# Transposing DMA in place of TensorE's transposes for the score operands of a hyperbolic transformer block, with a new order of the work on all engines

**Profiler page.** One profiled execution on the slowest core, in us unless ns is written; L12 is line 12 of the kernel. 1 busy time (PEld: TensorE's weight loads), 2 busy tenths in 40 slices (PEclk: granted clock), 3 DMA queues, 4 the chain that ended last, 5 costly groups with the idle time before them and its releaser, 6 DMA issues.

```text
span 827.7 us, 29731 instructions
## 1 busy us (share of the span) xinstructions
PE 691.9 (84%) x9393; PEld 514.0 (62%) x9393; DVE 715.3 (86%) x2231; ACT 580.6 (70%) x1627; POOL 355.9 (43%) x682
## 2 busy tenths in 40 slices
PE   5957999898999989999899999623778999889996
PEld 2746777777777777777777777511335555555555
DVE  3767899999999999999999999866988888888885
ACT  1125787777877777777778777633668888878874
POOL 1005555565555655555655556310233233233231
PEclk9969999999999999999999999955989999999999
DMA  9931111111112111111111110022343555455533
GB/s 325 358 83 61 39 54 58 57 55 46 51 57 57 57 45 52 55 57 57 49 50 53 57 57 21 24 68 65 86 116 109 136 153 145 127 136 154 143 100 102
DMA packets 51811, 73.99 MB, mean 89 GB/s; under 512 B 7081, under 2 KB 34609, under 8 KB 51762
## 3 DMA queue, kind: packets, MB, share of 16 engines
q1 hardware_dynamic: 49970, 70.55, 29.1%
q10 hardware_dynamic: 1792, 2.89, 1.0%
HBM read 64.24 MB, written 9.18 MB: 89 GB/s over the span
## 4 chain that ended last, share of the span: by engine, by line
issue 30%; PE 19%; DVE 19%; ACT 12%; DVEq 4%; DMA 3%; POOL 2%; SPq 1%; ACTq 0%; POOLq 0%
PE p_s L855 8%; ACT usq L635 5%; PE p_s L963 3%; ACT tT L630 3%; DVEq L50 2%; DMA mod_b<-mod_rows 2%; DVE qk L1237 2%; PE p_qkv L963 2%; DVE g_all L1196 1%; PE p_t L949 1%; DVE t L1145 1%; PE p_o L977 1%; PE p_o L976 1%; PE p_o L975 1%; DVE junk L1203 1%
## 5 line engine op out<-in xcount | busy, mean ns | idle before, releaser
L898 PE MATMUL p_qkv<-wqkv,tT 128*128 128x256 f32 x768 | 189.9, 385 | 2.0 <-DVE u L1161 2.0
L898 PEld LDWEIGHTS p_qkv<-wqkv,tT 128*128 128x128 f32 x768 | 136.4, 193 | 19.1 <-ACT tT L630 2.4
L477 POOL TENSOR_TENSOR qk<-qk 128x512 f16<-128x512 f32 x64 | 74.1, 1158 | 100.4 <-ACT qk L614 100.4
L619 ACT ACTIVATE qkT<-p_s 128x1024 f32<-128x1024 f32 x64 | 65.5, 1024 | 73.7 <-PE p_s L855 73.7
L855 PE MATMUL p_s<-ident,qk 128*128 128x128 f16 x1024 | 69.1, 221 | 32.7 <-DVE qk L1237 32.7
L912 PEld LDWEIGHTS p_o<-v,pT 64*64 64x64 f32 x4096 | 68.2, 136 | 36.0 <-issue 36.0
L912 PE MATMUL p_o<-v,pT 64*64 64x17 f32 x4096 | 72.6, 209 | 12.2 <-ACT pT L666 12.2
L855 PEld LDWEIGHTS p_s<-ident,qk 128*128 128x128 f16 x1024 | 58.0, 98 | 38.8 <-DVE qk L1237 38.7
L666 ACT ACTIVATE pT<-p_s 128x1024 f32<-128x1024 f32 x64 | 65.5, 1024 | 19.8 <-PE p_s L888 19.7
L1196 DVE SCALAR_TENSOR_TENSOR g_all<-z,gate 128x256 f32 (+1 forms) x64 | 63.9, 998 | 13.1 <-issue 13.1
L872 PE MATMUL p_oz<-wo,oT 128*128 128x256 f32 x256 | 74.2, 413 | 0.9 <-ACT oT L624 0.9
(11 more groups left out here) (268 smaller groups left out, 1720.4 us busy)
## 6 DMA issues: line engine op xcount, KB each, us to landing
mod<-mod_rows SPq DMA_DIRECT2D x128, 128.0 KB, 2.9
x_all<-in_x SPq DMA_DIRECT2D x8, 1024.0 KB, 14.2
gate<-mod_rows SPq DMA_DIRECT2D x128, 64.0 KB, 2.5
mod<-mod_rows SPq DMA_DIRECT2D x32, 256.0 KB, 4.1
mod_b<-mod_rows SPq DMA_DIRECT2D x32, 256.0 KB, 4.1
out<-x_all SPq DMA_DIRECT2D x32, 256.0 KB, 2.2
gate<-gate_rows SPq DMA_DIRECT2D x32, 128.0 KB, 3.4
bqkv<-gate_rows SPq DMA_DIRECT2D x32, 128.0 KB, 3.9
```

The lines of the kernel that those rows point to most:

```text
L477: pool.tensor_tensor(low, qk[:, :].rearrange("p (a h d) -> p a h d", a=2, d=HD), qk4[:, :, :, 0, :], ALU.subtract).then_inc(low_ready, 1)
L619: act.activation(qkT[:, :, :, :].rearrange("p a g n -> p (a g n)").bitcast(F32), p_s[:, :], ACT.Copy).then_inc(qkT_ready, 1)
L898: mm = pe.matmul(p_qkv[:, a * D:a * D + D], tT[:, k, c, :], wqkv[:, c, a * D:a * D + D], start=c == 0, stop=c == C - 1)
```

**Starting point.**

| | before |
|---|---|
| median of 3 runs | 830.49 us (829.25 to 831.02) |
| profiled execution | 829.5 us, span 827.7 us |
| TensorE matmul (PE) busy | 691.9 us, 84% |
| TensorE weight load (PEld) busy | 514.0 us, 62% |
| VectorE (DVE) busy | 715.3 us, 86% |
| ScalarE (ACT) busy | 580.6 us, 70% |
| GpSimd (POOL) busy | 355.9 us, 43% |
| DMA | 73.99 MB, mean 89 GB/s |
| granted TensorE clock | 0.956 of full speed on average |

**Reference program.**

```python
ada = t_emb @ w_ada + b_ada
sh_msa, sc_msa, g_msa, sh_mlp, sc_mlp, g_mlp = jnp.split(ada, 6, axis=-1)
xn = layer_norm(logmap0(x))
xm = expmap0(xn * (1 + sc_msa) + sh_msa)
q = _to_heads(plin(xm, w_q, b_q))        # plin(x, w, b) = expmap0(logmap0(x) @ w + b)
k = _to_heads(plin(xm, w_k, b_k))        # 16 heads of 16 features
v = _to_heads(plin(xm, w_v, b_v))
qt, kt, vt = (logmap0(q), logmap0(k), logmap0(v))
scores = jnp.einsum('bhqd,bhkd->bhqk', qt, kt) / math.sqrt(HD)
attn = jax.nn.softmax(scores, axis=-1)
out_h = expmap0(jnp.einsum('bhqk,bhkd->bhqd', attn, vt))
attn_out = plin(_from_heads(out_h), w_o, b_o)
x = mobius_add(residual, expmap0(g_msa * logmap0(attn_out)))
... # the same with w_f1, w_f2 for the MLP; mobius_add; plus the input x
```

**Patch.**

`qkT` is no longer made by TensorE and ScalarE: SyncE issues one transposing DMA per tile, from SBUF to SBUF, 128 x 2048 f16 (512 KB), when the parts of the tile are complete and the scores of the tile before have been computed. The source is double-buffered (the second buffer shares the memory of `mod_b`, which is otherwise used from the MLP stage on; `bias_left` moves to `xa`). The parts are guarded by `qkT_in`, the DMA's completion. The product with the values (`attend`) moves from the end of the slot of the scores (lag 5) to the next one (lag 6), between the projection's second and third part; `project` on VectorE moves from lag 3 to the end of the slot at lag 2, `square_z` from lag 6 to lag 7, and the order within a slot is new on TensorE, VectorE, ScalarE and GpSimd. What is computed stays the same.

```diff
...
@@ -173,13 +172,15 @@
         gates2 = (gate[:, :, :], bqkv[:, 0:2 * D].rearrange("p (j d) -> p j d", j=2))
         mod_b = sb("mod_b", [P, 2, 2 * D])
         mods2 = (mod[:, :, :], mod_b[:, :, :])
+        qk4s = (qk4[:, :, :, :, :], mod_b[:, :, :].rearrange("p j n -> p (j n)").bitcast(F16).rearrange(
+            "p (a h r d) -> p a h r d", a=2, h=H, r=4))
         lnx2 = (lnx, t)
         t2 = qkT[:, :, :, :].rearrange("p a g n -> p (a g n)").bitcast(F32).rearrange(
             "p (k j d) -> p k j d", k=2, j=2)
         t2T = qk4[:, :, :, :, :].rearrange("p a h r d -> p (a h r d)").bitcast(F32).rearrange(
             "p (k j c n) -> p k j c n", k=2, j=2, c=C)
         t2s = pT[:, :, :, :].rearrange("p e g n -> p (e g n)").rearrange("p (k j d) -> p k j d", k=2, j=2)
-        bias_left = mod_b[:, 0, :]
+        bias_left = xa[:, :, :].rearrange("p j d -> p (j d)")
         ss2 = sb("ss2", [P, 2])
         rt2 = sb("rt2", [P, 2])
         ct2 = sb("ct2", [P, 2, 2])
...
@@ -379,6 +379,13 @@
                     after(sp, t_ready, i - 1)
                     for b in range(TB):
                         sp.dma_start(mod[S * b:S * b + S, k, :], mod_row(i, b, 0, 2 * D)).then_inc(mod_in[k], 16)
+                if on(h, off, L_H):
+                    i, k = 2 * h + off - L_H, (off - L_H) % 2
+                    sp.wait_ge(again_ready, 2 * i + 2)
+                    after(sp, s_psum, i)
+                    sp.sem_inc(rows_begun, 1)
+                    sp.dma_start(qkT[:, :, :, :].rearrange("p a g n -> p (a g) n"),
+                                 qk4s[k].rearrange("p a h r d -> p (a h r d)"), transpose=True).then_inc(qkT_in, 16)
                 if on(h, off, L_L):
                     i, k = 2 * h + off - L_L, (off - L_L) % 2
                     after(sp, zg_ready, i - 1)
@@ -468,13 +475,14 @@
                 pool.tensor_tensor(v[:, k, :, 0:HD], u[:, k, 2 * D:3 * D].rearrange("p (h d) -> p h d", d=HD),
                                    fac[:, 2 * H:3 * H].unsqueeze(2).broadcast_to([P, H, HD]), ALU.mult).then_inc(v_ready, 1)
-            def low_parts(i):
+            def low_parts(i, k):
                 pool.wait_ge(high_ready, i + 1)
                 pool.wait_ge(qk_ready, 2 * i + 2)
-                after(pool, qkT_psum, i)
-                low = bass.AP(qk4[:, :, :, :, :].tensor, 2 * HD, [[8 * H * HD, P], [4 * H * HD - HD, 2], [4 * HD, H], [1, HD]])
-                pool.tensor_tensor(low, qk[:, :].rearrange("p (a h d) -> p a h d", a=2, d=HD), qk4[:, :, :, 0, :],
+                after(pool, qkT_in, 16 * (i - 1))
+                big = qk4s[k]
+                low = bass.AP(big.tensor, big.offset + 2 * HD, [[8 * H * HD, P], [4 * H * HD - HD, 2], [4 * HD, H], [1, HD]])
+                pool.tensor_tensor(low, qk[:, :].rearrange("p (a h d) -> p a h d", a=2, d=HD), big[:, :, :, 0, :],
                                    ALU.subtract).then_inc(low_ready, 1)
             def keep_stats(i, k):
@@ -484,12 +492,11 @@
                 pool.tensor_copy(stats[:, bass.ds(i, 1), :].rearrange("p a n -> p (a n)"), st[:, k, :]).then_inc(stats_kept, 1)
             def slot(h, off):
-                if on(h, off, L_E):
-                    scale_v(2 * h + off - L_E, (off - L_E) % 2)
                 if on(h, off, L_C):
                     token_root(2 * h + off - L_C, (off - L_C) % 2)
                 if on(h, off, L_E):
-                    low_parts(2 * h + off - L_E)
+                    low_parts(2 * h + off - L_E, (off - L_E) % 2)
+                    scale_v(2 * h + off - L_E, (off - L_E) % 2)
                 if on(h, off, L_D):
                     head_roots(2 * h + off - L_D)
                 if on(h, off, L_G):
@@ -605,18 +612,11 @@
             act.activation(bias_left[0:3, :].rearrange("p (b n) -> p b n", n=P)[:, NORM_COLS, :],
                            p_oz[0:3, D:2 * D].rearrange("p (b n) -> p b n", n=P), ACT.Copy, scale=2.0).then_inc(ffw_made, 1)
-            def high_parts(i):
+            def high_parts(i, k):
                 act.wait_ge(qk_ready, 2 * i + 2)
-                after(act, qkT_psum, i)
-                after(act, low_ready, i)
-                after(act, again_ready, 2 * i)
-                act.activation(qk4[:, :, :, 0, :], qk[:, :].rearrange("p (a h d) -> p a h d", a=2, d=HD), ACT.Copy).then_inc(high_ready, 1)
-
-            def evac_qkT(i):
-                act.wait_ge(qkT_psum, i + 1)
-                after(act, s_psum, i)
-                act.activation(qkT[:, :, :, :].rearrange("p a g n -> p (a g n)").bitcast(F32), p_s[:, :], ACT.Copy).then_inc(qkT_ready, 1)
+                after(act, qkT_in, 16 * (i - 1))
+                act.activation(qk4s[k][:, :, :, 0, :], qk[:, :].rearrange("p (a h d) -> p a h d", a=2, d=HD), ACT.Copy).then_inc(high_ready, 1)
             def evac_oT(i):
                 act.wait_ge(oT_psum, i + 1)
@@ -667,26 +667,24 @@
                                ACT.Exp, scale=SCALE / (QK_UP * QK_UP)).then_inc(p_ready, 1)
             def slot(h, off):
-                if on(h, off, L_H):
-                    evac_qkT(2 * h + off - L_H)
+                if on(h, off, L_D):
+                    square_u(2 * h + off - L_D, (off - L_D) % 2)
                 if on(h, off, L_B):
                     evac_tT(2 * h + off - L_B, (off - L_B) % 2)
+                if on(h, off, L_G):
+                    square_z(2 * h + off - L_G, (off - L_G) % 2)
+                if on(h, off, L_E):
+                    high_parts(2 * h + off - L_E, (off - L_E) % 2)
+                if on(h, off, L_A):
+                    square_t(2 * h + off - L_A, (off - L_A) % 2)
                 if on(h, off, L_D):
-                    square_u(2 * h + off - L_D, (off - L_D) % 2)
+                    inverse_norms(2 * h + off - L_D)
                 if on(h, off, L_L):
                     evac_oT(2 * h + off - L_L)
-                if on(h, off, L_E):
-                    high_parts(2 * h + off - L_E)
                 if on(h, off, L_H):
                     exp_scores(2 * h + off - L_H)
-                if on(h, off, L_D):
-                    inverse_norms(2 * h + off - L_D)
-                if on(h, off, L_A):
-                    square_t(2 * h + off - L_A, (off - L_A) % 2)
                 if on(h, off, L_G):
                     square_zg(2 * h + off - L_G, (off - L_G) % 2)
-                if on(h, off, L_L):
-                    square_z(2 * h + off - L_L, (off - L_L) % 2)
             run_tiles(act, slot)
...
@@ -846,16 +843,6 @@
                     mm = pe.transpose(p_t[:, c * P:c * P + P], t[:, c * P:c * P + P], ident[:, :])
                 mm.then_inc(tT_psum, 1)
-            def transpose_qk(i):
-
-                pe.wait_ge(again_ready, 2 * i + 2)
-                after(pe, p_ready, i)
-                for a in range(2):
-                    for g in range(G):
-                        mm = pe.transpose(p_qkT[:, a, g, :], qk4[:, a, 2 * g:2 * g + 2, :, :].rearrange("p h r d -> p (h r d)"),
-                                          ident16[:, :])
-                mm.then_inc(qkT_psum, 1)
-
             def output_waits(i):
                 pe.wait_ge(o_ready, i + 1)
@@ -874,7 +861,8 @@
             def scores_wait(i):
-                pe.wait_ge(qkT_ready, i + 1)
+                pe.wait_ge(qkT_in, 16 * i + 16)
+                after(pe, p_ready, i)
             def scores(i):
@@ -916,29 +904,26 @@
             def slot(h, off):
                 if isinstance(h, int) and 2 * h + off == 2:
                     pe.wait_ge(ffw_made, 8)
-                if on(h, off, L_H):
-                    transpose_qk(2 * h + off - L_H)
                 if on(h, off, L_B):
                     transpose_t(2 * h + off - L_B)
                 if on(h, off, L_C):
                     i, k = 2 * h + off - L_C, (off - L_C) % 2
                     qkv(i, k, 0)
+                    qkv(i, k, 1)
+                if on(h, off, L_L):
+                    attend(2 * h + off - L_L, (off - L_L) % 2)
+                if on(h, off, L_C):
+                    qkv(i, k, 2).then_inc(qkv_psum, 1)
                 if on(h, off, L_L):
                     output_waits(2 * h + off - L_L)
-                if on(h, off, L_C):
-                    qkv(i, k, 1)
+                if on(h, off, L_H):
+                    scores_wait(2 * h + off - L_H)
                 if on(h, off, L_L):
                     transpose_o(2 * h + off - L_L)
-                if on(h, off, L_H):
-                    scores_wait(2 * h + off - L_H)
-                if on(h, off, L_C):
-                    qkv(i, k, 2).then_inc(qkv_psum, 1)
                 if on(h, off, L_H):
                     scores(2 * h + off - L_H)
                 if on(h, off, L_L):
                     project_o(2 * h + off - L_L)
-                if on(h, off, L_H):
-                    attend(2 * h + off - L_H, (off - L_H) % 2)
             run_tiles(pe, slot)
...
@@ -1227,52 +1211,48 @@
```

(58 more changed lines are left out.)

**After the run.** Faster: a run takes 1.6% less time than it did.

| | before | after |
|---|---|---|
| median | 829.87 us (827.97 to 831.02, 4 runs) | 816.04 us (812.08 to 817.76, 4 runs) |
| profiled execution's span | 827.7 us | 815.0 us |
| PE busy | 691.9 us | 655.6 us |
| DVE busy | 715.3 us | 671.9 us |
| ACT busy | 580.6 us | 531.5 us |

The ratio of after to before is 0.9841, with a 95% interval of 0.9823 to 0.9859: faster by 1.6%, about 13 us.

The account below looks back on a forecast made before the run. VectorE, busy 94.96 of 100 us in the attention stage, was taken to bound the kernel. 14 us from its idle time and 6 us from its gating multiply made 20 us less: 810 us, range 793 to 890 us.

Parts of the forecast that it names:

- VectorE sets the pace: Attention stage: VectorE, busy 94.96 of 100 us, bounds it, so TensorE's 1.1 us per tile can't return in full.
- 14 us from VectorE's idle time: Attention stage: VectorE idles 0.37 us per tile, at most 24 us over 64 tiles; 14 us counted as gain.
- 6 us from the stalled multiply: VectorE's gating multiply beside GpSimd, 998 ns against 0.42 us: a tenth of a microsecond per tile won back, 6 us.
- Only 14 of 24 us of idle time counted: Attention stage: idle gain held to 14 us, as norms' roots stand between one slot's sums and the next's factors.
- The way to the other side: Attention stage: 7.1 us transfer makes an 8.6 us loop, 77 us more, 907 us; slower by over 0.2% given 0.40.

**Why the prediction was right in its direction and wrong in parts of its sum.**

The cause of the measured outcome, 829.87 to 816.04 us, is the new order of the engines, which keeps VectorE's two-operand multiplies away from GpSimd's two large instructions, its subtraction of the low parts of q and k and its scaling of v (VectorE's gating multiply fell from 998 to 409 ns); it isn't the transposing DMA. With the new order and TensorE's transposes left in, without any DMA, the kernel took 813.27 us, ratio 0.9809 (0.9762 to 0.9856) against 0.9841 (0.9823 to 0.9859) with the DMA: no difference that can be told. With the DMA in the old order it took 872.96 us, since TensorE then waits for the transfer. With the old order and nothing changed but GpSimd's subtraction of the low parts, cut to one head of 16, it took 814.62 us: with this stall gone alone the old order is as fast as the whole change. And with the whole change, but VectorE's modulation (the scale and shift of the normalised tokens, in two instructions) moved beside that subtraction, it took 888.71 us; 0.87 us of the 1.17 us more per tile were longer busy time of VectorE.

The mechanism: before, VectorE's gating multiply, which reads two operands from SBUF, took 998 ns in the mean. In the timeline it starts 0.14 us into GpSimd's 1.16 us subtraction in one tile and 0.69 us into it in another, and ends 0.28 and 0.27 us behind it. After, it takes 409 ns, and what runs beside the subtraction is a sum with one operand, 0.95 us in both kernels. The multiply now runs beside GpSimd's short steps for the roots; there it is the last of these, `roots`, that got longer, from 293 to 354 ns in the mean. The two scaling multiplies of q and k, which stood beside GpSimd's scaling of v and now stand apart from it, fell from 589 to 421 ns each. That is 0.93 us per tile by the means. VectorE's busy time fell by less, 43.4 us or 0.68 us per tile: neighbouring records overlap, and overlapped more before (between 100 and 500 us they add up to 445 us with 380 us busy before, and to 403 with 352 after). For the gating multiply the stall is shown by the runs above; for the scaling multiplies it is read from the timelines alone.

The Trainium skill, page "SBUF — State Buffer", section "Who interferes with whom", says that a VectorE instruction with two SBUF inputs contends with a GpSimd instruction that reads SBUF, that one of the two then fully waits, and that on trn2 a reduction never contends. The traces of both kernels agree: 998 against 409 ns for the multiply, 0.95 us for the reduction beside the subtraction and away from it. That the wait is a full one isn't quite seen: the multiply takes 0.41 us alone and ends 0.28 us behind the subtraction.

Point by point:

- **VectorE sets the pace, so TensorE's 1.08 us and ScalarE's 1.02 us per tile can't come back in full: right, and stronger than said.** Taking them away gave nothing that can be measured in this order (816.04 with the DMA, 813.27 us without). Without the DMA TensorE was busy 96 of 100 us, and VectorE waited for it only 9.5 us in 42 tiles. In the kernel before, the page puts 8% of the chain that ended last on these transposes, the largest share of any line; a place on that chain didn't make them the gain. What they would be worth in the old order isn't shown.
- **14 us from VectorE's idle time: wrong.** The idle time was 5.04 us in 100 and should have shrunk; it rose to 12.14 us. The prediction took almost all busy time as work that stays and idle time as what can be won. Here the busy time held the waiting: a stalled instruction counts as busy.
- **6 us from the stalled multiply: right in kind, the term mis-sized.** The prediction saw 998 ns beside 0.42 us for an instruction of the same size, but counted 0.1 us per tile, and it gave the scaling multiplies no term. The gating multiply alone lost 0.59 us per tile, the two scaling multiplies another 0.17 us each, and VectorE's busy time fell by 43.4 us (715.3 to 671.9).
- **Why 43 us less busy gave only 13 us: not named in the prediction.** The new order sets dependent instructions of VectorE side by side: the factors directly behind the limit that they read (idle 7.9 us in 43 tiles) and the second half of the modulation directly behind the first (6.2 us in 41); before, with other instructions between, 0.5 and 0.0 us stood there. Moving the first half of the modulation between the limit and the factors, which parts both pairs, took the kernel with the DMA from 816.04 to 800.58 us.
- **Only 14 of 24 us of idle time counted, since the roots of the norms (GpSimd's) still stand between one slot's sums and the next slot's factors: wrong for the new order.** VectorE waited for them three times in the whole run, 1.9 us. In the old order the wait was covered by the stall (six times, 4.6 us); with the subtraction cut there, 15.7 us of waits for them appeared in 43 tiles.
- **The way to the other side, a transfer of 7.1 us that closes a loop of 8.6 us: the size was wrong, the kind of loop real.** It was worked out from the 14.2 us in which 1 MB of x lands, while eight such loads queue at once; the transfer took 4.2 to 4.3 us. In the new order it is waited for once in 42 tiles (1.0 us). In the old order 4.3 us were too much: there VectorE's copies of the parts of q and k end late, the scores, the exponential and the roots for the next slot hang on them, and the kernel got 45 us slower.

So the forecast of 810 us came near 816.04 us by luck, with two errors that offset each other: too much from idle time, too little from the stall. What the DMA is worth depends on how much of a tile's time VectorE needs. With the dependent pairs set apart and TensorE's transposes kept, TensorE is busy 98.30 of 100 us and VectorE waits for it 0.65 us per tile; there the DMA saves 7 us (800.58 against 807.48 us). In the order that was measured it saves nothing.

**What to carry to other kernels.**

An engine's busy time isn't its work: compare the mean of each instruction with that of another of the same size on the same engine, and where it is twice as long, look in the timeline for what runs beside it. Where the instructions of one engine add up to the time, what counts is which neighbours' work lies beside each of them, and that none stands directly behind the one whose result it needs. Work taken from an engine that doesn't set the pace pays only after the pacing engine has become shorter; test the move and the new order apart.

**What the runs showed of the hardware that wasn't expected.**

- The transposing DMA makes many small packets: those under 512 B went from 7,081 to 140,202, some 2,080 per tile for 512 KB, and the queue's share of the 16 engines' time from 29.1 to 51.7%. SyncE spends 1.7 to 1.9 us on each issue. No row shows that it slowed the other engines; the 128 KB of modulation rows landed in 2.8 us, 2.9 us before.
  The Trainium skill, page "Advanced Engine Details and Errata", section "X-Bar Transpose (TRN2)", says that such DMAs are as fast as plain ones and expects 350 to 400 GB/s; an estimate from that page is 1.3 to 1.5 us for 512 KB. The trace is above the estimate: each of the 64 transfers is a burst of 2,048 packets of 256 B that takes some 2.6 us from the first packet to the last, and in the stretch from 314 to 316 us, full of such packets, the queue moved 214 GB/s. The measurement decides. The rest of the 4.3 us lies ahead of the burst and behind it: issued at 312.75 us, its first packets run at about 313.9 us.
- In the two pairs here VectorE is idle 0.15 and 0.20 us between an instruction and the next, which needs its result, and not when another stands between.
- The granted clock was 0.98 in the attention stage of the kernel after, 1.00 before and in both runs of the new order with TensorE's transposes; in the kernel after, TensorE's sequence had gaps of 0.95 us in the mean, 1.3 at most, ahead of the output's transposes. The projection's matmuls took 389 instead of 379 ns in the mean. With the modulation moved beside the subtraction the gaps grew to 1.5 us in the mean, 2.2 at most, and the clock fell to 0.90 to 0.91, a mean between the two levels of 2.4 and 1.2 GHz. The old order with the DMA kept 1.00 with TensorE busy only 82 of 100 us; its gaps were up to 0.8 us. With the DMA and the pairs set apart the clock was 0.98 to 1.00 with gaps of up to 2.1 us, so the length of the gaps alone doesn't tell it. In the kernel after VectorE waits for TensorE 4.3 us in 42 tiles, so the lower clock can cost little there; its price wasn't measured.
